# A sign network in three bf16 parts and low-rank projections as row tiles, in a four-layer fp32 kernel

**Trace summary.** The page is one execution under the profiler, slowest core; times in us unless marked ns, Lnnn a source line. Parts: engine busy times, 40 slices in busy tenths (PEclk is TensorE's granted clock), DMA queues, the critical chain, the costliest instruction groups (busy, mean ns, idle before and its releaser), DMA issues. The chain is left out here.

```text
span 2222.8 us, 38255 instructions
## 1 busy us (share of the span) xinstructions
PE 1994.5 (90%) x15261; PEld 1405.3 (63%) x15261; DVE 1445.3 (65%) x2009; ACT 1172.9 (53%) x2278; POOL 787.5 (35%) x461
## 2 busy tenths in 40 slices
PE   6999999999499776899999999998589999987998
PEld 5777775444488555756666666666356666654666
DVE  4665654333699794467677676766289999966544
ACT  4333332333445375556565565655379999972222
POOL 4222221212100363023434334343378888850000
PEclk9999999999699997999999999999779999998999
DMA  2000000000000002000000000000000000004452
GB/s 73 18 18 18 24 13 3 0 0 1 2 1 1 1 1 60 4 10 1 1 1 1 1 1 2 1 1 1 1 1 2 2 2 2 2 5 113 99 108 58
DMA packets 31199, 36.36 MB, mean 16 GB/s; under 512 B 6160, under 2 KB 19664, under 8 KB 31024
## 3 DMA queue, kind: packets, MB, share of 16 engines
q1 hardware_dynamic: 31024, 33.92, 6.2%
HBM read 31.35 MB, written 2.56 MB: 15 GB/s over the span
## 5 line engine op out<-in xcount | busy, mean ns | idle before, releaser
L2086 POOL TENSOR_TENSOR b_lg<-b_lg,b_decay 128x2048 f32<-128x2048 f32 x64 | 290.8, 4544 | 52.4 <-DVE b_lg L2050 52.4
L1772 POOL TENSOR_TENSOR gl_AT<-gl_AT 128x768 f32<-128x768 f32 x64 | 130.0, 2031 | 377.7 <-DVE gl_AT L1716 377.7
L2013 ACT ACTIVATE b_lg<-b_lg,b_nm 128x256 f32<-128x256 f32 x512 | 217.7, 502 | 6.9 <-DVE b_nm L2055 6.9
L2050 DVE TENSOR_SCALAR b_lg<-ps 128x2048 f32<-128x2048 f32 x64 | 146.6, 2291 | 40.6 <-PE ps L1915 39.5
L1932 PE MATMUL ps<-eye,b_lg 128*128 128x128 f32 x1024 | 141.5, 282 | 14.4 <-ACT b_lg L2013 13.7
L2055 DVE TENSOR_REDUCE b_nm<-b_lg 128x8 f32<-128x2048 f32 x64 | 145.6, 2275 | 1.7 <-POOL b_lg L2086 1.5
L163 PE MATMUL ps<-m_diag,m_g 128*128 128x128 f32 x1024 | 129.4, 288 | 17.7 <-DVE m_g L244 15.0
L1932 PEld LDWEIGHTS ps<-eye,b_lg 128*128 128x128 f32 x1024 | 114.4, 144 | 47.8 <-ACT b_lg L2013 23.6
L244 DVE TENSOR_TENSOR_SCAN m_g<-m_du,m_a 128x1028 f32<-128x1028 f32 x64 | 140.9, 2276 | 2.0 <-PE ps L163 1.2
L163 PEld LDWEIGHTS ps<-m_diag,m_g 128*128 128x128 f32 x1024 | 124.3, 201 | 25.5 <-DVE m_g L244 13.0
L1494 PEld LDWEIGHTS ps<-gl_qk 64*64 64x64 f32 x3072 | 81.3, 133 | 76.2 <-issue 38.4
(11 more groups left out here) (375 smaller groups left out, 4849.3 us busy)
## 6 DMA issues: line engine op xcount, KB each, us to landing
x_gb<-gate_rows SPq DMA_DIRECT2D x14, 1024.0 KB, 10.0
l_w<-in_wl SPq DMA_DIRECT2D x12, 322.0 KB, 2.9
x_res<-in_x SPq DMA_DIRECT2D x8, 256.0 KB, 5.0
x_gb<-gate_rows SPq DMA_DIRECT2D x16, 128.0 KB, 3.1
out<-x_res SPq DMA_DIRECT2D x8, 256.0 KB, 2.3
x_w<-in_x_w SPq DMA_DIRECT2D x3, 576.0 KB, 5.1
l_spread<-kw_rows SPq DMA_DIRECT2D x12, 128.0 KB, 2.4
gl_bias<-in_g_bg SPq DMA_DIRECT2D x1, 512.0 KB, 5.4
```

What stands on the lines that cost most here:

```text
L1772: nc.gpsimd.tensor_tensor(A[:, 0], A[:, 0], A[:, 1], ALU.add).then_inc(s_sum, 1)
L2013: ins = nc.scalar.activation(lg[:, s % LG, k // 2, k % 2], lg[:, s % LG, k // 2, k % 2], ACT.Exp, bias=nm[:, s % LG, k:k + 1])
L2050: nc.vector.tensor_scalar(lg[:, s % LG].rearrange("p g t k -> p (g t k)"), ps[:, 0:4].rearrange("p g k -> p (g k)"), -CLAMP, CLAMP, ALU.ma ...
L2086: nc.gpsimd.tensor_tensor(lg[:, s % LG].rearrange("p g t k -> p g (t k)"), lg[:, s % LG].rearrange("p g t k -> p g (t k)"), decay[:].rearr ...
```

**Timings so far.**

| | us |
|---|---|
| time, median of 3 runs (lowest to highest) | 2228.35 (2223.11 to 2233.4) |
| the profiled execution: its time / its span | 2224.6 / 2222.8 |
| busy in the span: TensorE products | 1994.5 |
| busy: VectorE, ScalarE, GpSimd | 1445.3, 1172.9, 787.5 |

**Computes.**

```python
def _L0_ffn_ref(x, k0, k1, k2, s0, s1, s2):      # k0: 256x512, k1: 512x512, k2: 512x128, booleans
    def _conn_dense(kernel_bool, x):
        return x @ jnp.where(kernel_bool, 1.0, -1.0)
    h = jnp.concatenate([x, -x], axis=-1)
    h = jax.nn.relu(s0 * _conn_dense(k0, h)) * 2
    h = jax.nn.relu(s1 * _conn_dense(k1, h)) * 2
    return s2 * _conn_dense(k2, h)

def _L2_attn_ref(x, Wq, Wk, Wv, Wo): ...         # causal softmax attention, one head of 128

def _L2_ffn_ref(x, ...):                         # gated linear attention, 8 heads of 64, chunks of 64
    q1, k1, v = x @ Wq * scale, x @ Wk, x @ Wv                        # 128 -> 512
    q2 = x @ Wqa @ Wqb * scale                                        # rank 64
    k2 = softmax per head of (x @ Wka @ Wkb)                          # rank 64
    gk1 = log_sigmoid(x @ Wg1a @ Wg1b + bg1) / 16                     # rank 16
    gk2 = log_sigmoid(x @ Wg2a @ Wg2b + bg2) / 16                     # rank 16
    e = softmax(x @ We); mask = one_hot(top_1(e)); rw = e * mask      # 4 experts
    o = gla(q1, k1, v, gk1) + sum over experts of gla(q2 * rw, k2 * rw, v, gk2 * mask)
    g = x @ Wga @ Wgb                                                 # rank 64
    o = o * rsqrt(mean(o * o) + eps) * norm_w * silu(g)
    return o @ Wo
```

**Change tried.** The network's hidden values are no longer scaled (the signs of `s0`, `s1` move into the weights, their sizes into the last scale) and are split into three bf16 parts: the high part is the ReLU in bf16 (ScalarE), VectorE forms what remains in fp32, ScalarE rounds it to the middle part, GpSimd subtracts to get the low part. The second and third products run on the three parts with bf16 weights of +1 and -1. The normalisation of a chunk moves from GpSimd to VectorE, and the last-read scales and rounding change places with the ReLUs.

In the gated attention only the pair of `q2` is still folded. For `k2`, `g` and the two decays a first product makes 64-row low-rank values (`low`), two batches ahead; the second products work on 64 or 32 rows and are issued in twos, one for each half of the array and each into a bank of its own. The mask products also go in twos. The transpose of a normalised batch and the row statistics come a step later.

```diff
@@ first_layer, TensorE @@
-                    pe.wait_ge(a_h0, ONE + 2 * u + 2)
-                    pe.wait_ge(d_h0, ONE + 2 * u + 2)
-                    for j in range(4):
-                        if j == 3 and u >= 1:
+                    for js in ((0, 1), (2, 3)):
+                        if js[0] == 2 and u >= 1:
                             pe.wait_ge(d_x, ONE + u)
-                        for k in range(4):
-                            mm = nc.tensor.matmul(ps[:, other + j], w1[:, k, P * j:P * j + P], h0[:, k], start=(k == 0), stop=(k == 3))
-                        mm.then_inc(s_h1, 1)
+                        for q, done in enumerate((a_hi0, a_mid0, g_lo0)):
+                            for k in range(4):
+                                pe.wait_ge(done, ONE + 4 * u + k + 1)
+                                for j in js:
+                                    mm = nc.tensor.matmul(ps[:, other + j], w1[:, k, P * j:P * j + P], PARTS0[:, q, k],
+                                                          start=(q == 0 and k == 0), stop=(q == 2 and k == 3))
...
                     for k in range(4):
-                        mm = nc.tensor.matmul(ps[:, mine], w2[:, k], h1[:, k], start=(k == 0), stop=(k == 3))
+                        for q, done in enumerate((a_hi1, a_mid1, g_lo1)):
+                            pe.wait_ge(done, ONE + 4 * u + k + 1)
+                            mm = nc.tensor.matmul(ps[:, mine], w2[:, k], PARTS1[:, q, k], start=(q == 0 and k == 0), stop=(q == 2 and k == 3))
@@ VectorE, ScalarE, GpSimd: the split @@
+                def rest_of(u, j, hi, done, bank, parts, out):
+                    dve.wait_ge(hi, ONE + 4 * u + j + 1)
+                    nc.vector.scalar_tensor_tensor(out=out[:, j], in0=ps[:, bank + j], scalar=0.0, in1=parts[:, 0, j],
+                                                   op0=ALU.max, op1=ALU.subtract).then_inc(done, 1)
+                def high(u, j, ready, done, bank, parts):
+                    act.wait_ge(ready, ONE + 4 * u + j + 1)
+                    nc.scalar.activation(parts[:, 0, j], ps[:, bank + j], ACT.Relu).then_inc(done, 1)
+                def middle(u, j, ready, done, parts, rest):
+                    act.wait_ge(ready, ONE + 4 * u + j + 1)
+                    nc.scalar.activation(parts[:, 1, j], rest[:, j], ACT.Copy).then_inc(done, 1)
+                def low(u, j, ready, done, parts, rest):
+                    pool.wait_ge(ready, ONE + 4 * u + j + 1)
+                    nc.gpsimd.tensor_tensor(parts[:, 2, j], rest[:, j], parts[:, 1, j], ALU.subtract).then_inc(done, 1)
...
@@ causal_attention, TensorE @@
-                        for k in range(2):
-                            nc.tensor.matmul(ps[:, k], raw["la"][0:lora[k][1], k], raw["lb"][0:lora[k][1], k], start=True, stop=True).then_inc(s_lora, 1)
-                    if s == B + 2:
-                        pe.wait_ge(s_lg, over(B - 1))
-                        pe.wait_ge(s_pte, over(B - 2))
-                        for k in range(2, 5):
-                            nc.tensor.matmul(ps[:, k], raw["la"][0:lora[k][1], k], raw["lb"][0:lora[k][1], k], start=True, stop=True).then_inc(s_lora, 1)
+                        nc.tensor.matmul(ps[:, 0], raw["la"][:], raw["lb"][:], start=True, stop=True).then_inc(s_lora, 1)
@@ gated_linear_attention @@
-        plan = ((("z", 1, 0), ("z", 1, 1), ("xt", -2, 0)),
-                (("z", 1, 2), ("z", 1, 3)),
-                (("k", 1, 0), ("ms", -1, 1)),
-                (("k", 1, 1), ("mT", 1, 0)),
-                (("same", 1, 0), ("pp", 1, 0)),
-                (("y", -1, 0), ("g", 0, 0), ("g", 0, 1)),
-                (("v", 1, 0), ("ms", 0, 0)),
-                (("v", 1, 1),))
+        between = {5: (("y", -1, 0),), 6: (("v", 1, 0),), 7: (("v", 1, 1),)}
+        after = {0: (("z", 1, 0), ("z", 1, 1)),
+                 1: (("z", 1, 2), ("z", 1, 3), ("xt", -2, 0)),
+                 2: (("k", 1, 0), ("k", 1, 1)),
+                 3: (("mT", 1, 0), ("ms", -1, 1)),
+                 4: (("same", 1, 0), ("pp", 1, 0)),
+                 5: (("g", 0, 0), ("g", 0, 1)),
+                 6: (),
+                 7: (("ms", 0, 0), ("low", 2, 0))}
...
-                    if kind == "z":
-                        nc.tensor.matmul(bank, tok(part % 2), gw[("z1", "z2")[part // 2]][:], start=True, stop=True).then_inc(s_zp, 1)
-                    elif kind == "k":
-                        nc.tensor.matmul(bank, tok(part), gw["k2"][:], start=True, stop=True).then_inc(s_kp, 1)
+                    if kind == "low":
+                        for i in range(3):
+                            for t in range(2):
+                                mm = nc.tensor.matmul(bank[64 * t:64 * t + 64, P * i:P * i + P], gw["first"][:, i], tok(t), start=True, stop=True,
+                                                      tile_position=(0, 64 * t))
+                        mm.then_inc(s_lp, 1)
...
+                def project_two(u, w):
+                    kind, b, part = u
+                    emptied(u)
+                    emptied(w)
+                    banks = [ps[:, bank_of(u)], ps[:, bank_of(w)]]
+                    a = low[:, b % 2]
+                    if kind in ("z", "k", "g"):
+                        pe.wait_ge(s_low, ONE + b + 1)
+                    if kind == "z":
+                        for t in range(2):
+                            R = slice(64 * t + 16 * part, 64 * t + 16 * part + 32)
+                            nc.tensor.matmul(banks[t], a[R, 2], gw["zb"][R], start=True, stop=True, tile_position=(R.start, 0)).then_inc(s_zp, 1)
+                    elif kind == "k":
+                        for t in range(2):
+                            R = slice(64 * t, 64 * t + 64)
+                            nc.tensor.matmul(banks[t], a[R, 0], gw["kb"][R], start=True, stop=True, tile_position=(R.start, 0)).then_inc(s_kp, 1)
+                    elif kind == "g":
+                        for f in range(NF):
+                            for t in range(2):
+                                R = slice(64 * t, 64 * t + 64)
+                                mm = nc.tensor.matmul(banks[t][:, P * f:P * f + P], gw["gb"][R, P * f:P * f + P], a[R, 1], start=True, stop=True,
+                                                      tile_position=(R.start, 0))
+                                if f == NF - 1:
+                                    mm.then_inc(s_gp, 1)
+                    else:
+                        pe.wait_ge(s_mt, ONE + b + 1)
+                        for t in range(2):
+                            for k, done in enumerate((s_smp, s_ppp)):
+                                R = slice(32 * k, 32 * k + NE)
+                                mm = nc.tensor.matmul(banks[k][:, T * t:T + P * t], mT[R, t], mT[R, t:2].rearrange("p t c -> p (t c)"),
+                                                      start=True, stop=True, tile_position=(32 * k, 0))
+                                if t == 1:
+                                    mm.then_inc(done, 1)
```

More of the change, by code:

```diff
@@ L295, in first_layer @@
         xsc = sb(own, "q_xsc", [P, 2, 3, 32])
-        h0, h1 = (t[:].rearrange("p (k b) c -> p k (b c)", k=4) for t in (U, N))
+        rest0, rest1 = (t[:].rearrange("p (k b) c -> p k (b c)", k=4) for t in (U, N))
+        parts = state[:].rearrange("p b c -> p (b c)").bitcast(BF16).rearrange("p (h q k t) -> p h q k t", h=2, q=3, k=4)
+        PARTS0, PARTS1 = parts[:, 0], parts[:, 1]
         kw_rows = nc.dram_tensor("kw_rows", (P, 2 * B), FP32)
@@ new lines, in sign_weights @@
+                        nc.vector.tensor_tensor(sign[:, 3], sc_in[:], sign[:, 0], ALU.mult).then_inc(s_sign, 1)
+                        dve.wait_ge(s_sign, ONE + 6)
+                        nc.vector.tensor_scalar(sc[:, 0:1], sign[:, 3, 0:1], sign[:, 3, 1:2], 8.0, ALU.mult, ALU.mult).then_inc(s_sign, 1)
+                        dve.wait_ge(s_sign, ONE + 7)
+                        nc.vector.tensor_scalar(sc[:, 2:3], sc[:, 0:1], sc_in[:, 2:3], None, ALU.mult).then_inc(s_wt, 1)
+                    elif l == 1:
+                        dve.wait_ge(s_k, ONE + 64)
+                        nc.vector.tensor_tensor(w0[:], k_raw[:, 0:512], k_raw[:, 512:1024], ALU.subtract).then_inc(s_sign0, 1)
+                    elif l == 8:
+                        dve.wait_ge(s_sign0, ONE + 1)
+                        nc.vector.tensor_scalar(w0[:], w0[:], sign[:, 0, 0:1], None, ALU.mult).then_inc(s_wt, 1)
@@ L692, in residual @@
                     ins.then_inc(d_ag, 1)
[L694 to L698, removed]
                 def rest(u):
@@ L710, in rest, with normal @@
                     ins.then_inc(d_prod, 1)
+                def normal(u):
+                    dve.wait_ge(a_rs, ONE + u + 1)
+                    for t in range(4 * u, 4 * u + 4):
+                        ins = nc.vector.tensor_scalar(xn[:, t], x[:, t], mv[:, t, 0:1], rs[:, t:t + 1], ALU.subtract, ALU.mult)
+                    ins.then_inc(d_n, 1)
```

(123 more changed lines are left out.)

88 lines of the change are left out of this document (40 added, 48 removed).

**Effect.** Run time went down by 3.5%.

The kernel after takes 2150.56 us (median; 2148.63 to 2153.81) beside 2227.81 us of the kernel before: a ratio of 0.9654, 95% interval 0.9627 to 0.968, or 77.3 us less.

A forecast was written before the change was run, and what follows sets the result against it. The prediction took TensorE to bound both changed stages. From 2228 us it took 23 for the network, 44 for the gated attention and 4 for the causal attention: 2157 us, 8 in 10 between 2118 and 2193.

The forecast's parts named there:

- TensorE bounds both stages, so what leaves it shortens the time: Network and gated attention: TensorE busy 47.45 and 48.25 of 50 us, other engines below 37, so less TensorE work saves time.
- Three bf16 products cost 655 ns against 873: Network: three bf16 products replace one fp32 product of 873 ns at 655 ns; 160 products save 35 us.
- The way to the other side: Network: a bf16 product costs a whole record, losing 70 us; kernel about 2263 us; slower was given 0.05.
- The split costs 1.5 us of waiting a chunk, 12 us in all: Network: the added splitting passes, about 3 us in line, overlap but cost 1.5 us of waiting per chunk, 12 in all.
- Row tiles overlap 1.6 times, 2.75 us a batch, 44 us in all: Gated attention: paired products fall from 8.3 to 5.2 us; fewer transposes save 0.45, low-rank products cost 0.8; net -44 us.
- Four folded weight products fewer save 3.5 us: Causal attention: four weight products fewer save 3.5 us, entered in the sum as -4.

**Why the prediction came out right, and where its reasons did not.**

**Main cause.** The 77.3 us are two independent halves: the first layer's network alone gave 40.2, the third layer's attentions alone 38.8. The network's half is mostly product time of TensorE, three bf16 products in place of one fp32: its busy time (below: its work) in that stage fell from 191.2 to 157.8 us, by 33.4 of the 37.2 that the stage lost. The gated attention's half, with its parts added one after another, is mostly the new order of the projections, which alone gave 24.3 us by removing two waits of TensorE per batch, then the paired mask products with 10.7 (two runs that differ in them: stage 636.0 and 625.1 us, gains over before 64.5 and 75.2). The row tiles of z, k and g, the most visible part, came last: with their low-rank products they took 26.2 us of work off TensorE, but its idle time rose by 23.2, and the stage lost only 2.9 us (625.1 to 622.2). What the tiles would give in the old order was not run.

**The forecast as a number** (2157 us, 2118 to 2193): measured 2150.56. It was a sum of -23, -44 and -4 us; the traces have -37.2, -36.6 and -4.1, and 1.9 more elsewhere. The network gained 14 us more than its terms and the gated attention 7 less. That these two errors partly cancelled is luck.

**TensorE bounds both stages, so what leaves it shortens the time.** Right for the network: its chunk went from 24.7 to 20.0 us with VectorE, ScalarE and GpSimd all busier. Largely right for the mask products of the gated attention: with the new order in place, pairing them took 14.6 us of work off TensorE and 10.9 off the stage. Not right for z, k and g, where 26.2 us of work gave 2.9. There 0.93 us of VectorE work taken out of a batch of the kernel after shortened it by 0.94 us, so VectorE's reading of the banks paces the middle of the batch.

**Three bf16 products cost 655 ns against 873.** Right: 216 ns each, 648 for three, against 858. The sum had 35 us for this, and TensorE's work in the stage fell by 33.4. The way to the other side, a whole fp32 record for each, did not occur.

**The split costs 1.5 us of waiting a chunk, 12 us in all.** This term was wrong, in sign too: TensorE's idle time in the stage fell from 28.9 to 25.1 us. The wait that TensorE had before in each chunk, about 1.2 us for VectorE's ReLU, was left out of the sum; after, it waits 0.56 us in a steady chunk. As the traces read, the passes of the split hide behind the products because these go part by part: all high parts first, then the middle, then the low; no other sequence of the parts was run. Moving the normalisation to VectorE also shortened the stage's end: four passes took 1.11 us there in place of 3.12 on GpSimd. With the low part's products cut to 64 columns, which took 22.8 us of work off TensorE, the kernel gained only 11.1 us more: the chain of the split is close to level with TensorE, but behind it.

**Row tiles overlap 1.6 times, 2.75 us a batch, 44 us in all.** The products did what was said: a pair of z took 1.06 us in place of 1.82, 1.7 times faster, and over the whole change 41.1 us of work left TensorE in this stage. The step that failed is the next one, that this time leaves the batch. With the tiles of z, k and g taken back and the new order kept the kernel took 2154.76 us, not the 2194 that I expected. Of what these tiles saved in a batch, 1.00 us went to the new low-rank products (0.8 in the sum), and 1.43 came back as waits, on which the sum had nothing: 0.64 us a batch without these tiles, 2.07 with them.

**The order was put at nothing.** The prediction read the stage as 48.25 busy of 50 us and left the remaining 1.75 us out of the sum. These are the two waits that TensorE had once in every batch of 38.83 us. A transpose and a row-statistics product stood in the order ahead of their operands: 0.93 us for GpSimd, 0.82 for ScalarE. A step later the operands are there. With the order alone the waits are 0.44 us and the batch 37.71. Over 16 batches that is 18 of the stage's 22.8 us. Of the other 5, 3.6 are the same wait for GpSimd near the end of the stage: in the next-to-last batch the transposes waited 4.56 us before, and in the new order not at all. The single moves inside the order, on TensorE and on the engines that read its banks, were not tried one by one. So the 22.6 us of idle time that the order removed and the 23.2 that the tiles of z, k and g brought, neither of them in the sum, nearly cancel: that the forecast of -44 came as near as it did to -36.6 is luck too.

**Four folded weight products fewer save 3.5 us.** The two traces have 4.1, but part of it seems to be TensorE's clock: the mean granted clock of that stage was 0.92 before and 0.95 after. With the code of before the stage took 68.3 to 68.7 us at 0.92 and 72.3 at 0.85 in the run of the network's half alone; with the code of after it took 64.5 to 64.6 at 0.95, 65.9 at 0.94 and 68.3 at 0.87. So the size of this term is right only roughly.

**What to carry to other kernels.**

An engine that is 96% busy still has its waits: list them with their releasers before pricing its work, since issuing a product a step later, when its operand is ready, took no work off any engine and was worth more here (24.3 us) than the row tiles. After a cut on the busiest engine, ask who has to empty what it fills: here a saving in front of a bank that another engine read late turned into a wait for that engine. Splitting an fp32 product with an exact bf16 operand into three bf16 products paid here, where the passes of the split run part by part beside the products.

**What the runs showed of the hardware that was not expected.**

Some of VectorE's short passes take longer where GpSimd now works beside them: the second rounding of 512 columns took 692 ns before (425 to 525 us) and 1528 after (400 to 500 us), and the scaling of 32 columns went from 181 to 710 ns. Before:

```profile
L724 DVE SCALAR_TENSOR_TENSOR q_unit<-q_step,q_unit 128x512 f32<-128x512 f32 x4 | 2.8, 692 | 0.1
```

After:

```profile
L748 DVE SCALAR_TENSOR_TENSOR q_unit<-q_step,q_unit 128x512 f32<-128x512 f32 x5 | 7.6, 1528 | 0.2
```

The trace of the kernel after shows more. At the end of the stage, where GpSimd stands still, the same passes take 691 and 181 ns again:

```profile
437.99 1.53 DVE L748 SCALAR_TENSOR_TENSOR q_unit<-q_step,q_unit 128x512 f32<-128x512 f32 x1
...
529.71 0.69 DVE L748 SCALAR_TENSOR_TENSOR q_unit<-q_step,q_unit 128x512 f32<-128x512 f32 x1
```

And the long ones end at a fixed time after GpSimd's pass that began before them: the rounding 0.55 us after it (438.97 and 439.52 in this chunk), the pass on 32 columns 0.04 us after it, in each of the last seven chunks that have such a pass. That looks like waiting for GpSimd rather than like running slowly. It goes the other way too: of GpSimd's four low parts of the second hidden layer in a chunk, the one that starts just after VectorE's first rounding took 1.65 to 1.67 us in these chunks, the other three 1.15 to 1.16. Other passes of VectorE, such as the reciprocal (352 ns beside GpSimd, 353 alone), are not touched. The Trainium skill ("GPSIMD Engine Reference", the table ahead of section 1.1) says that the two engines share their SBUF interfaces, with contention for some of VectorE's instructions. The trace fits that, but no run varied it alone. What it cost is small: that slower pass is the one for which TensorE waits 0.16 us a chunk in the third product.
